# Eight buffers of x in SBUF, one buffer of transposed x, and the program written out for all tiles

**Trace summary.** The page is one execution under the profiler, slowest core; times in us unless marked ns, Lnnn a source line. Parts: engine busy times, 40 slices in busy tenths (PEclk is TensorE's granted clock), DMA queues, the critical chain, the costliest instruction groups (busy, mean ns, idle before and its releaser), DMA issues.

```text
span 696.2 us, 11062 instructions
## 1 busy us (share of the span) xinstructions
PE 550.3 (79%) x3904; PEld 365.6 (53%) x3904; DVE 477.9 (69%) x816; ACT 181.8 (26%) x192; POOL 274.1 (39%) x183
## 2 busy tenths in 40 slices
PE   5696986959869597786969869698796978869880
PEld 3473754627456374654727556374554736546440
DVE  2487775957758587675866768577675876759771
ACT  3241322314123141321413223141221413223110
POOL 1354442444425353342543424443342543424540
PEclk9899897989989899898998989999898998989995
DMA  8999999999999999999999999999999999999996
GB/s 344 428 430 424 431 429 411 410 381 435 406 397 423 385 430 395 435 425 397 404 389 431 426 400 430 396 430 403 411 422 389 425 404 428 430 402 401 425 432 291
DMA packets 22046, 285.14 MB, mean 410 GB/s; under 512 B 2448, under 2 KB 2448, under 8 KB 2960
## 3 DMA queue, kind: packets, MB, share of 16 engines
q1 hardware_dynamic: 22032, 284.96, 98.9%
HBM read 24.90 MB, written 260.05 MB: 409 GB/s over the span
## 4 chain that ended last, share of the span: by engine, by line
issue 52%; POOL 34%; PE 5%; DMA 4%; DVE 2%; POOLq 0%; ACT 0%; DVEq 0%; ACTq 0%; SPq 0%
POOL ring L350 34%; PE psum L218 4%; DMA y<-ring 4%; DVE ring L325 2%; DMA x_sb<-x 1%; PE psum L203 1%; POOLq L347 0%; ACT L293 0%; ACT ring L301 0%; ACT x_t L293 0%; DVEq L98 0%; POOLq L356 0%; DVEq L281 0%; DVEq L272 0%; ACTq L281 0%
## 5 line engine op out<-in xcount | busy, mean ns | idle before, releaser
L325 DVE TENSOR_TENSOR ring<-psum,x_sb 128x256 f32<-128x256 f32 (+15 forms) x816 | 477.9, 652 | 204.2 <-PE psum L218 133.5
L218 PE MATMUL psum<-w_sb,x_t 64*128 64x512 f32 (+7 forms) x2880 | 524.6, 498 | 45.0 <-DVE ring L325 39.6
L350 POOL TENSOR_TENSOR ring<-ring,x_sb 128x1024 f32<-128x1024 f32 (+5 forms) x176 | 273.3, 1568 | 401.9 <-ACT ring L301 401.9
L218 PEld LDWEIGHTS psum<-w_sb,x_t 64*128 64x128 f32 x2880 | 319.1, 198 | 199.3 <-DVE ring L325 124.3
L301 ACT COPY ring<-psum 128x1024 f32<-128x1024 f32 x112 | 113.5, 1013 | 365.6 <-PE psum L218 318.6
L203 PE MATMUL psum<-ident,x_sb 64*128 64x64 f32 x1024 | 55.1, 245 | 82.4 <-DMA x_sb<-x 76.1
L203 PEld LDWEIGHTS psum<-ident,x_sb 64*128 64x128 f32 x1024 | 56.8, 158 | 112.7 <-issue 106.2
L293 ACT COPY x_t<-psum 128x768 f32<-128x768 f32 (+1 forms) x79 | 67.2, 851 | 119.7 <-PE psum L203 117.8
L293 ACT ACT_TABLE_LOAD x1 | 1.3, 1283 | 6.8 <-PE psum L203 6.8
L340 POOL TENSOR_SCALAR_AFFINE_SELECT ident<-ident 128x128 f32<-128x128 f32 x1 | 0.3, 294 | 0.1
L337 POOL MEMSET ident<- 128x128 f32 x1 | 0.2, 205 | 0.3 <-POOLq L372 0.3
## 6 DMA issues: line engine op xcount, KB each, us to landing
y<-ring SPq DMA_DIRECT2D x128, 1984.0 KB, 13.2
x_sb<-x SPq DMA_DIRECT2D x15, 1024.0 KB, 16.1
w_sb<-w SPq DMA_DIRECT2D x4, 1024.0 KB, 12.5
w_sb<-w SPq DMA_DIRECT2D x2, 1280.0 KB, 20.5
w_sb<-w SPq DMA_DIRECT2D x1, 768.0 KB, 7.7
x_sb<-x SPq DMA_DIRECT2D x1, 544.0 KB, 4.6
w_sb<-w SPq DMA_DIRECT2D x1, 512.0 KB, 5.6
x_sb<-x SPq DMA_DIRECT2D x1, 480.0 KB, 6.3
```

The source lines that it names most:

```text
L218: product = nc.tensor.matmul(in_psum(slot, lo, hi), x_t[rows, tile_parity, LEFT[lo] + 1 - h, :], w_sb[rows, col:col + (hi - lo) * D], star ...
L325: last = nc.vector.tensor_tensor(in_ring(lo, hi), in_psum(n % SLOTS, lo, hi), right_factors((half + 1) % X_BUFS, lo, hi), ALU.mult)
L350: last = nc.gpsimd.tensor_tensor(in_ring(lo, hi), in_ring(lo, hi), right_factors((half + 1) % X_BUFS, lo, hi), ALU.mult)
```

**Timings so far.**

| quantity | value |
| --- | --- |
| time, median of 3 | 697.48 us |
| time of the profiled execution | 697.98 us |
| its span in the trace | 696.2 us |
| TensorE busy (matmul) | 550.3 us, 79% |
| VectorE busy | 477.9 us, 69% |
| GpSimd busy | 274.1 us, 39% |
| ScalarE busy | 181.8 us, 26% |
| DMA moved | 285.14 MB, mean 410 GB/s |

**Computes.**

```python
# inputs: (2048, 32, 64) fp32; W: (496, 64, 64) fp32; output: (2048, 496, 64) fp32
idx_i, idx_j = np.triu_indices(32, k=1)
vi = inputs[:, idx_i, :]
vj = inputs[:, idx_j, :]
vidots = jnp.einsum('bpd,pde->bpe', vi, W)
return vidots * vj
```

**Patch.** The number of x buffers goes from two to eight. The tiles 0 to 7 are all loaded at the start, ahead of the first store; tiles 8 to 11 are loaded together after the last store of tile 3, and tiles 12 to 15 together after the last store of tile 7. Transposed x has one buffer instead of two: the first three of the five parts of the next tile are transposed after fills 15, 22 and 27 of this tile, when their places are no longer read, and the last two after fills 2 and 6 of the tile itself. The loop is gone: each engine's program is written out for all 16 tiles, and every wait is for a constant in place of a computed register.

```diff
-X_BUFS = 2
+X_BUFS = 8
+X_BATCH = 4
 X_ROW = (F + 1) * D
 HEAD = 17
 W_GROUPS = (0, 2, 5, 9, 13, 17, 21, 26, FILLS)
 
 
-def products(lo, hi):
-    return [("products", n) for n in range(lo, hi)]
-
-
-
-
-STEADY = (products(0, 12) + [("next", (0, 8))] + products(12, 16) + [("next", (8, 14))] + products(16, 20)
-          + [("next", (14, 20))] + products(20, 24) + [("next", (20, 26))] + products(24, 28)
-          + [("next", (26, 32))] + products(28, 31))
-FIRST = ([("own", (0, 8))] + products(0, 2) + [("own", (8, 16))] + products(2, 4) + [("own", (16, 24))]
-         + products(4, 6) + [("own", (24, 32))] + products(6, 12) + STEADY[12:])
-LAST = [fill for fill in STEADY if fill[0] != "next"]
-BODIES = (TILES - 2) // 2
+
+X_PARTS = ((0, 8), (8, 14), (14, 20), (20, 26), (26, 32))
+FIRST_X_PARTS = ((0, 8), (8, 16), (16, 24), (24, 32))
+NEXT_PART_AFTER = {15: 0, 22: 1, 27: 2}
+OWN_PART_AFTER = {2: 3, 6: 4}
+
+
+def fills_in_order():
+
+
+    order = []
+    for t in range(TILES):
+        for n in range(FILLS):
+            if t == 0 and n % 2 == 0 and n // 2 < len(FIRST_X_PARTS):
+                order.append(("turn", 0, FIRST_X_PARTS[n // 2]))
+            order.append(("products", t, n))
+            if t > 0 and n in OWN_PART_AFTER:
+                order.append(("turn", t, X_PARTS[OWN_PART_AFTER[n]]))
+            if t + 1 < TILES and n in NEXT_PART_AFTER:
+                order.append(("turn", t + 1, X_PARTS[NEXT_PART_AFTER[n]]))
+    return order
+
+
+ORDER = fills_in_order()
+PLACE = {fill: n for n, fill in enumerate(ORDER)}
 
 
 TO_SCALAR = (2, 6, 10, 14, 18, 22, 26)
 
...
+def parts_for(tile, fill):
 
     last_entry = max(LEFT[lo] + (lo // BANK_PAIRS % 2 == 0)
                      for lo, _ in runs(fill * FILL, (fill + 1) * FILL, BANK_PAIRS))
-    made_in, kind = (FIRST, "own") if order is FIRST else (STEADY, "next")
-    places = [n for n, (k, part) in enumerate(made_in) if k == kind and part[0] <= last_entry]
-    return [(n % SLOTS, n // SLOTS + 1 - (0 if order is FIRST else len(STEADY) // SLOTS)) for n in places]
+    return [PLACE["turn", tile, part] for part in (X_PARTS if tile else FIRST_X_PARTS) if part[0] <= last_entry]
...
-        x_t = sbuf("x_t", [ROWS, 2, F, ROWS], fp32)
+        x_t = sbuf("x_t", [ROWS, F, ROWS], fp32)
...
-        def right_factors(buf, lo, hi):
+        def right_factors(tile, lo, hi):
             j = lo - first_pair(LEFT[lo]) + LEFT[lo] + 1
-            return x_sb[:, buf, (j + 1) * D:(j + 1 + hi - lo) * D]
-
-        def stored_before(body, half, c):
-            return upto(body, half, 16 * STORES // RING, 16 * (c // RING))
+            return x_sb[:, tile % X_BUFS, (j + 1) * D:(j + 1 + hi - lo) * D]
...
-            def stores(order, body, half):
-                for c in range(STORES):
-                    last = ((c + 1) * CHUNK - 1) // FILL
-                    by_vector = order.index(("products", max(n for n in range(last + 1) if n not in TO_SCALAR)))
-                    vector_count = freed_before(order, body, half, by_vector) + 1
-                    gpsimd_count = upto(body, half, len(TO_SCALAR), sum(n <= last for n in TO_SCALAR))
-                    sp.compute_val(vector_count)
-                    sp.compute_val(gpsimd_count)
-                    sp.compute_val(((body * 2 + (half + 1)) * (ROWS * PAIRS * D) + c * CHUNK * D) * 4)
-                    sp.wait_ge(freed[by_vector % SLOTS], vector_count)
-                    sp.wait_ge(multiplied, gpsimd_count)
-                    sp.dma_start(y[body * 2 + (half + 1), c, :, :],
-                                 in_ring(c * CHUNK, (c + 1) * CHUNK)).then_inc(stored[c % RING], 16)
-
-            def load_x(body, half):
-
-                buf = (half + 1) % X_BUFS
-                sp.dma_start(x_sb[:, buf, D:], x[body * 2 + (half + 3), :, :]).then_inc(x_loaded[buf], 16)
+            def load_x(tile):
+                sp.dma_start(x_sb[:, tile % X_BUFS, D:], x[tile, :, :]).then_inc(x_loaded[tile % X_BUFS], 16)
+
+            def store(tile, c):
+                last = ((c + 1) * CHUNK - 1) // FILL
+                by_vector = PLACE["products", tile, max(n for n in range(last + 1) if n not in TO_SCALAR)]
+                sp.wait_ge(freed[by_vector % SLOTS], by_vector // SLOTS + 1)
+                sp.wait_ge(multiplied, tile * len(TO_SCALAR) + sum(n <= last for n in TO_SCALAR))
+                sp.dma_start(y[tile, c, :, :], in_ring(c * CHUNK, (c + 1) * CHUNK)).then_inc(stored[c % RING], 16)
 
             sp.dma_start(x_sb[:, 0, D:(HEAD + 1) * D], x[0, :, 0:HEAD * D]).then_inc(x_head_loaded, 16)
             load_w(0)
             sp.dma_start(x_sb[:, 0, (HEAD + 1) * D:], x[0, :, HEAD * D:]).then_inc(x_loaded[0], 16)
             for g in range(1, len(w_loaded)):
                 load_w(g)
-            sp.dma_start(x_sb[:, 1, D:], x[1, :, :]).then_inc(x_loaded[1], 16)
-            stores(FIRST, 0, -1)
-            load_x(0, -1)
-            with sp.Fori(0, BODIES - 1) as body:
-                for half in range(2):
-                    stores(STEADY, body, half)
-                    load_x(body, half)
-            stores(STEADY, BODIES - 1, 0)
-            load_x(BODIES - 1, 0)
-            stores(STEADY, BODIES - 1, 1)
-            stores(LAST, BODIES, 0)
+            for tile in range(1, X_BUFS):
+                load_x(tile)
+            for tile in range(TILES):
+                for c in range(STORES):
+                    store(tile, c)
+
+                if (tile + 1) % X_BATCH == 0:
+                    for later in range(tile + 1 - X_BATCH + X_BUFS, min(tile + 1 + X_BUFS, TILES)):
+                        load_x(later)
...
-            def fills(order, body, half):
-                tile = half + 1
-                seen = [0 if order is FIRST else -len(STEADY)] * SLOTS
-
-                def wait_for_freed(slot, times):
-                    if times > seen[slot]:
-                        seen[slot] = times
-                        free_at = freed_at(order, body, half, times)
-                        pe.compute_val(free_at)
-                        pe.wait_ge(freed[slot], free_at)
-
-                for n, (kind, which) in enumerate(order):
-                    slot = n % SLOTS
-                    wait_for_freed(slot, n // SLOTS)
-                    if kind == "products":
-                        if order is FIRST and which in W_GROUPS:
-                            pe.wait_ge(w_loaded[W_GROUPS.index(which)], 16)
-                        for part_slot, times in parts_for(order, which):
-                            wait_for_freed(part_slot, times)
-                        multiply(slot, tile % 2, which)
-                        continue
-                    of = tile + (kind == "next")
-                    buf = of % X_BUFS
-                    if which[0] == 0:
-                        if order is FIRST and kind == "own":
-                            pe.wait_ge(x_padded, 1)
-                            pe.wait_ge(x_head_loaded, 16)
-                        else:
-                            loaded_at = body * 16 + 16 * (1 + of // 2)
-                            pe.compute_val(loaded_at)
-                            pe.wait_ge(x_loaded[buf], loaded_at)
-                    elif order is FIRST and kind == "own" and which == (16, 24):
-                        pe.wait_ge(x_loaded[0], 16)
-
-                    pe.sem_inc(turns_begun, 1)
-                    transposes(slot, buf, which)
+            seen = [0] * SLOTS
+
+            def wait_for_freed(slot, times):
+                if times > seen[slot]:
+                    seen[slot] = times
+                    pe.wait_ge(freed[slot], times)
 
             pe.wait_ge(ident_ready, 1)
-            fills(FIRST, 0, -1)
-            with pe.Fori(0, BODIES) as body:
-                for half in range(2):
-                    fills(STEADY, body, half)
-            fills(LAST, BODIES, 0)
-
-        def wait_for_fill(engine, order, body, half, n):
-            filled_at = fill_count(order, body, half, n)
-            engine.compute_val(filled_at)
+            pe.wait_ge(x_padded, 1)
+            for n, (kind, tile, which) in enumerate(ORDER):
+                slot = n % SLOTS
+                wait_for_freed(slot, n // SLOTS)
+                if kind == "products":
+                    if tile == 0 and which in W_GROUPS:
+                        pe.wait_ge(w_loaded[W_GROUPS.index(which)], 16)
+                    for part in parts_for(tile, which):
+                        wait_for_freed(part % SLOTS, part // SLOTS + 1)
+                    multiply(slot, which)
+                else:
+                    if tile == 0 and which[0] == 0:
+                        pe.wait_ge(x_head_loaded, 16)
+                    elif which[0] == (16 if tile == 0 else 0):
+                        pe.wait_ge(x_loaded[tile % X_BUFS], 16 * (tile // X_BUFS + 1))
+                    transposes(slot, tile % X_BUFS, which)
...
+                if kind == "turn":
+                    lo, hi = which
```

(130 more changed lines are left out.)

**Estimate beforehand.** The prediction took the DMA queue to bound the kernel. Twelve x-load cuts gave 19 us and restarts perhaps 5, less about 3 for batches and code fetch: 21 us gained, so 676 us, range 666 to 691.

**Effect.** The kernel now needs 0.58% less time.

The kernel after takes 693.47 us (median of five, 693.11 to 693.93) beside 697.48 us before: ratio 0.9942, 95% interval 0.9929 to 0.9955. It is faster by 4 us, where 21 us were forecast, and lies above the range of 666 to 691 us.

The account below looks back on a forecast made before the run.

Parts of the forecast that it names:

- the DMA queue bounds the kernel: Whole kernel: the queue's packets take 98.9% of sixteen engines' span, and 284.96 MB go through it.
- the rate has room: DMA queue: slices 1 to 5 move 428 GB/s on average, slices 6 to 38 only 412, so the rate can rise.
- The average of 426 GB/s: Whole kernel after the change: the average transfer rate expected near 426 GB/s, once 21 us are gained.
- each x load among the stores loses about 1.6 us beyond its bytes: Where an x load cuts into the stores: about 1.6 us lost each, 19 us for twelve cuts removed.
- The dips: Rate where x loads cut into stores: 297 GB/s at 316 us, 311 and 348 at 356 to 364, against about 436.
- the restarts after TensorE's wait for x: TensorE restarts at a low clock, engines having too little to store: 1 us each, perhaps 5 us gained in all.
- the written-out program must be fetched: Code fetched through the same DMA engines: with some loss at the load batches, takes back about 3 us.
- the strongest way to slower: Code fetches stall TensorE, the four-chunk ring runs dry: 2 us in sixteen tiles, 32 us, ending at 708; slower 0.06.

**Why the prediction was wrong.**

**The main cause.** One DMA engine of sixteen sets the pace, and the change leaves it as many bytes to move as before. It lagged in the kernel before too, where the last of the sixteen parts of a store landed 2.5 to 4.7 us after the fifteenth in the second half of the run. While the compute engines work, its packets take 615 ns on average in place of 592, and after some 250 us all stores of the kernel after go at its pace: 39.2 us for the eight stores of a tile in place of 37.7. With the engines' work left out, and every load and store kept, the kernel took 673.64 us and held 37.7 us in most tiles without a load; with the engines' work it takes 693.47. Added up over 15 tiles by the landing of the last part, it is 609.4 us against 590.5. The forecast of 676 us lacked most of these 20 us.

**That the DMA queue bounds the kernel was right.** With half of each store left out the same engines' work was done in 548.4 us, so it is not the engines that hold the kernel at 693.

**That the rate has room, up to the 428 GB/s of the early slices, was the step that failed.** The early rate is not one that the kernel could hold. In the early slices most of the engines run ahead of the slowest; the ring of four chunks lets them get 7.4 us ahead, and then they wait for it, because a chunk is free only when its last part has landed. Until then the mean rate of sixteen engines shows mostly how fast the others are, and only when they are held up does it show the slowest. The kernel after shows it with no load in the way: 429 GB/s from 70 to 180 us, 415 from 400 to 670 us. The average of 426 GB/s that the forecast gave beside its time does not go with it either: 285.14 MB in 676 us are 422.

**That each x load among the stores loses about 1.6 us beyond its bytes, 19 us in twelve tiles, failed with it; this term was worth nothing.** With two x buffers and one load behind each tile's stores, but the rest of the change kept, the kernel took 692.36 us, no more than with eight buffers and batches. The dips were there in that run, 331 and 335 GB/s in stretches of 4 us. The slowest engine paid 2.4 us for a load of 1 MB among the stores and 2.45 to 2.7 us for one in a batch, in both cases about what the bytes cost. In the kernel before it is the same: the last part of the store behind a load lands 7.3 to 7.9 us after the one before it in most tiles, and those of other stores 4.7 to 5.1 us. So the dip is in the other engines, and what they lose in it they would have waited anyway.

**That the restarts after TensorE's wait for x give about 5 us came out in size, in part by luck.** All of the gain is in what remains when the x schedule is put back: 697.21 to 692.36 us in that comparison, 4.9 us. In it TensorE waits 9.2 us for x in place of 76.1, and a tile takes 41.6 us from last part to last part in most tiles where the kernel before took 41.8 to 42.5. But the term was read, at 1 us a restart, from a dip of the mean rate (329 GB/s at 332 us), the sign that misled for the loads, and TensorE had its full clock there again (granted clock 1.00; the low level of 1.2 GHz, 0.50 and then 0.71 on average, stood in the eight us before, at 444 and 417 GB/s). By the last parts twelve of the fourteen tiles with a load gain, 0.2 to 1.4 us each. The later places of the transposes, after fills 15, 22 and 27 and then 2 and 6 of the next tile, are the likeliest reason: the load lands before TensorE asks for it. TensorE's loop is not the reason: with it put back the kernel after took 694.14 us beside 698.03, the same ratio. The loops of the other four engines were not tried apart, so this attribution is not shown by itself.

**That the written-out program must be fetched was right, and its price was small.** Written out for TensorE alone, the kernel before took 699.34 us beside 698.23, with 31 blocks of 16 KB in place of 8; with TensorE's loop put back, the kernel after took 694.14 us with 8 blocks, no less than its 693.47 with 30. So the strongest way to slower, a ring run dry by fetches at 2 us a tile, was not there. The Trainium skill, on the page "Runtime: NRT & Kernel Launch", section "Instruction fetch mechanics", says that instructions come in blocks of 16 KiB through a DMA queue of the sequencer's own while the current block runs, at a cost that is mostly hidden; the trace agrees, with 30 blocks and 0.49 MB in the queue for instructions, and 1.1 us as the price of 23 blocks in the kernel before.

**What to carry to other kernels.**

A store ends when its slowest DMA engine ends, so the GB/s of a slice is not a rate that a kernel can hold: look at when the first, the last but one and the last part of the same store land, early and late, and take the pace from the last. A dip in the mean rate cost nothing here, as the slowest engine still had a queue; measure the queue once with the engines' work left out (here 673.6 us) and the engines once with fewer bytes (548.4 us), before a gap in the rate is entered into a sum. Rearranging loads that such an engine must move anyway bought nothing here (693.47 us with eight buffers, 692.36 with two).

**What the runs showed of the hardware.**

One DMA engine has longer packets while the compute engines work, 615 ns in place of 592 for 15,872 bytes; with no engine at work most packets of all sixteen take 592 ns to the end and the spread of a store's parts stays at 1.1 to 2.9 us. Over all sixteen engines the packets of the kernel after average 594 ns from 70 to 180 us and 602 ns from 400 to 670 us, so those of the others lengthen a little too once they are held to the slowest one's pace. What of the engines' work lengthens those of the slowest is open; it is not the fetch of TensorE's program, as the lag stayed without it. The Trainium skill, on the page "DMA: Bandwidth & Descriptors", section "Latency and other measured facts", says that the DMA engines 7 and 15 are usually the slower ones in traces, and guesses at descriptor rings that only transfers issued from GpSimd have. All loads and stores here are issued from SyncE, and one engine is slow all the same; its number is not in this trace.

Cutting a store of 128 rows into 112 and 16 rows, which keeps the bytes and gives each piece rows in multiples of sixteen, cost 3.3 us a cut, (709.88 - 693.47) / 5, two thirds of the time of a whole store of 4.9 us; cut into 120 and 8 rows it cost 5.3 us. With the cuts at 112 rows 330 packets of 15,872 bytes took over 800 ns, up to 3.4 us, where the kernel after had 87, up to 1.3 us; why is open.
